# Four work banks in rotation for the gate's projection and all other sums of the feed-forward steps

## The chip, the cores and the metric

The kernel runs on one core of one Trainium2 chip. The time is that of one whole execution on the device in microseconds (us); several executions are timed and their median is given. The trace comes from one further execution under the hardware profiler, whose own time and span are given beside the others.

## What is computed

The reference is one block on an input of 8 sequences of 1024 tokens with 512 features: a state-space layer with a gate, a residual sum and layer norm, then a feed-forward layer with quantised weights, a residual sum and layer norm. Cut to what matters:

```
x_and_z = x @ W_in + b_in                 # 512 -> 2*1024; the second half is the gate z
x_conv  = causal conv of 4 taps over x_proj, per channel
h_t     = tanh(x_conv_t @ A + h_(t-1))    # 16 states, one after the other in time
y       = sigmoid(z) * (h @ C.T + Dp * x_conv)
x1      = layernorm(x + y @ W_out + b_out)
n       = layernorm(x1) * ln_gamma + ln_beta
f       = silu(n @ w1 + b1)               # 512 -> 2048, w1 and w2 with a scale
x2      = x1 + 0.5 * (f @ w2 + b2)        # per group of 128 rows
out     = layernorm(x2)
```

## The kernel before

The 1024 time positions are cut into 16 chunks of 64, so a chunk has 8 x 64 = 512 tokens, the free size of every large matmul (128x512). The chunks go through a software pipeline of rounds. In round r TensorE (PE) works on the x projection of chunk r (`R.f`), on gate, state read-out and output projection of chunk r-1 (`R.m`), on the feed-forward of chunk r-2 (`R.b`) and turns the result of chunk r-3 (`R.d`) back. Rounds 2 to 15, fourteen in all, run the same `body`; `first_rounds` and `last_rounds` fill and drain the pipeline. Every engine has its program written out in order, and semaphores tie the engines together; nothing is scheduled at run time.

The feed-forward part of a round has 18 steps (`STEPS`), s = 0 to 17. In step s PE computes the first product of 128 hidden features, four sums `fc1(s, g)`, one for each group of weight scales, and, two steps behind, the second product `fc2(s-2, m)`, m = 0 to 3. Both are a pair of matmuls (high and low half of the right side): L1546 and L1547 for fc1, L1556 and L1557 for fc2. Between them stand the pieces of the other work:
- the gate's projection `z(e, k)`, e = 0 to 7: one sum of 128 gate features over four quarters k, each quarter three matmuls (L1424 to L1426 into `work`). z(0) stands in step 0, z(1) in step 1, z(e) in step 2e-1, its quarters between the products;
- the output projection `out(e, t)` (L1424 to L1426 into `acc`), in the even steps from 4 on;
- the state read-out `ch(e)`, one matmul (L1623), at the end of step 0 and of each odd step;
- `u` (L1575) at the end of step 8 and `select` (L1588) in step 9.

All sums except `out` go to four PSUM banks, `work0` to `work3`. z has `work3` for itself (`ZBANK`); the others take `work0` to `work2` in strict turn (`BANK`, `n % 3` over `ORDER`). Before PE writes a bank it waits, by `bank_before`, until the reader of the bank's previous content is done. The readers: for fc1(s,0) ACT (L594), for fc1(s,1..3) VectorE (DVE, L1049); for fc2(k,0..1) DVE (L1069; L1060 for k = 0), for fc2(k,2..3) ACT (L625; L616 for k = 0), except that from k = 12 on DVE reads m = 2 too; for ch(e) DVE (L1088); for z(e) ACT's tanh (L670), which stands in ACT's queue at the end of the same odd step, behind the reads of fc2 and, in steps 8 to 11, behind one normalisation of x1 (L563); tanh(1) stands in step 2 behind the read of fc1(2,0). silu is computed by ACT (L607, L608), its low half by POOL (L1321), and fc2(k,0) waits for both halves.

Of the kernel before, what the change touches and what calls it, by code (L numbers as in the profile page):

```python
# [36 lines left out]
ACT = mybir.ActivationFunctionType  # L37
# [11 lines left out]
LAST = CHUNKS - 1  # L49
# [85 lines left out]
def step_products(s, i):

    return [("fc1", (s, i))] * (s < KF) + [("fc2", (s - LAG, i))] * (s >= LAG) \
        + [("select", 0)] * (s == STEP_SEL and i == 1)


def small_products(s):

    names = [("ch", 0)] if s == 0 else []
    if s % 2 == 1 and s < 2 * KE - 1:
        names.append(("ch", (s + 1) // 2))
    if s == STEP_U:
        names.append(("u", 0))
    return names
# [31 lines left out]
def seq_block_kernel(nc, xT_d, x_d, win_d, wout_d, q1_d, q2_d, par_d, bout_d, b2_d, a_d, ct_d,  # L180
                     selu_d, selh_d, ident_d, out_d):
    ctx = ExitStack()
    with ctx:
# [57 lines left out]
        ZBANK, H_BANK = 3, 2  # L241
        CH_FIRST = (0, 1, 3)
        Z_LAST = (3, 0) * (KE // 2)
        XP_BANK = (3, 0, 3, 0, 3, 0, 0, 3)
# [285 lines left out]
        def _(act):  # L530
# [890 lines left out]
        def _(pe):  # L1421
# [74 lines left out]
            def reader(R, kind, n):  # L1496

                if kind == "fc1" and R.has_b:
                    s, g = n
                    return (s_a0, nth(R.b, KF, s + 1)) if g == 0 else (s_acc, nth(R.b, 3 * KF, 3 * s + g))  # L1500
                if kind == "fc2" and R.has_b:
                    return (s_zd, nth(R.b, N_ZDVE, n_zdve(*n))) if on_dve(*n) else (s_za, nth(R.b, N_ZACT, n_zact(*n)))
                if kind == "ch" and R.has_m:
                    return s_v, nth(R.m, 8, n + 1)
                if kind == "u" and R.has_f:
                    return s_upart, nth(R.f, 1, 1)
                if kind == "select" and R.has_f:
# [12 lines left out]
            def tail_reader(c, kind, n):  # L1520
# [134 lines left out]
            def body(R):  # L1655

                for e in range(KE):
# [20 lines left out]
                for i in range(4):  # L1678
                    products(R, 0, i)
                if R.has_m:  # L1680
                    for k in range(KD):
                        z_proj(R, 0, k)
                    ch_step(R, 0)

                for e in range(1, KE + 1):
                    for i in range(4):
                        if e == 1:
                            products(R, 1, i)
                            if R.has_m and i > 0:
                                z_proj(R, 1, i - 1)  # L1690
                        if R.has_m and 1 < e < KE:
                            z_proj(R, e, i)
                        if R.has_m and e == KE and i > 0:
                            out_step(R, KE - 2, i - 1)
                        if e > 1:
                            products(R, 2 * e - 1, i)
                        if R.has_f and 2 * e - 1 == STEP_SEL and i == 1:
                            u_select(R.f, bank(R.f, "select", 0), bank_before(R, "select", 0))
                    if R.has_m and e == 1:
                        z_proj(R, 1, KD - 1)  # L1700
                    if R.has_m and e < KE:
                        ch_step(R, e)
                    for i in range(4):
                        if R.has_m and 2 <= e < KE:
                            out_step(R, e - 2, i)
                        if R.has_m and e == KE and i < 3:
                            out_step(R, KE - 2 + (i + 3) // 4, (i + 3) % 4)
                        products(R, 2 * e, i)
                    if R.has_f and 2 * e == STEP_U:
                        u_proj(R.f, bank(R.f, "u", 0), bank_before(R, "u", 0))  # L1710

                for i in range(4):
                    if R.has_m and i < 2:
                        out_step(R, KE - 1, i + 2)
                    products(R, STEPS - 1, i)
# [170 lines left out]
```

## Time and profile before

| | |
|---|---|
| time, median of 3 | 2140.45 us (2139.52 to 2140.49) |
| profiled execution, its own time | 2140.25 us |
| its span | 2138.5 us |
| mean granted TensorE clock | 0.995 |
| busy: PE, DVE, ACT, POOL | 98%, 82%, 75%, 53% |

The span is the time from the first to the last instruction. Busy is the share of it in which an engine executes something; PE's matmuls overlap in the records (one lasts 0.38 us, the next starts 0.216 us after it), so that a short wait does not show as idle time of PE. The matmul of a sum that has to wait starts late, and that is read from the starts in the timeline. Times in the rows below are from the start of the span; they are of the seventh of the fourteen rounds, whose feed-forward steps begin at 916.69: step 1 at 921.55, step 2 at 926.08, step 4 at 936.91, step 5 at 943.40, step 8 at 962.71, step 10 at 977.72, step 12 at 990.37, step 14 at 1002.77, step 15 at 1008.81, step 16 at 1014.92.

### The profile page before, as it was taken

Reading aid. Unit: us, or ns where it says so; the run is one execution under the profiler, and the core shown is the slowest. Engines: PE = TensorE matmul, PEld = TensorE weight load, DVE = VectorE, ACT = ScalarE, POOL = GpSimd, SP = SyncE. Lnnn points to the kernel's source line nnn. Section 1 sums busy time; section 2 is a strip of 40 time slices with the busy share of each in tenths; the row PEclk is TensorE's granted clock in tenths of the full one; section 3 lists DMA queues with packets and bytes.
Section 4 is the critical chain, followed back from the end, with each engine's and each line's share of the span. In section 5 each row is a group of like instructions: output and inputs, shape, how many; then the busy total and the mean of one; then the engine's idle time right before and its main releaser. Section 6 shows DMA issues by size and latency. Waiting matters only on the chain.

```text
span 2138.5 us, 32353 instructions
## 1 busy us (share of the span) xinstructions
PE 2085.4 (98%) x10262; PEld 909.8 (43%) x10262; DVE 1763.1 (82%) x2808; ACT 1612.6 (75%) x3207; POOL 1124.8 (53%) x912
## 2 busy tenths in 40 slices
PE   8899999999999999999999999999999999999896
PEld 3344444444444444444444444444444444444332
DVE  8777887978878788887888879788787888876887
ACT  5777868787787877878778687877878778786576
POOL 0427366362754627556373663627546275563767
PEclk9999999999999999999999999999999999999999
DMA  6400001010000100001000010100001000010001
GB/s 217 148 11 13 28 21 40 1 50 11 30 31 1 50 11 30 30 21 41 1 31 30 20 40 1 51 11 29 31 1 50 11 30 30 21 40 1 21 1 40
DMA packets 15355, 68.19 MB, mean 32 GB/s; under 512 B 1952, under 2 KB 3616, under 8 KB 9936
## 3 DMA queue, kind: packets, MB, share of 16 engines
q1 hardware_dynamic: 15184, 66.10, 8.8%
q8 instruction: 83, 1.36, 0.3%
q14 instruction: 88, 0.72, 0.1%
HBM read 49.32 MB, written 16.78 MB: 31 GB/s over the span
## 4 chain that ended last, share of the span: by engine, by line
PE 78%; DVE 9%; issue 7%; ACT 2%; POOL 2%; DMA 1%; DVEq 0%; SPq 0%; ACTq 0%; POOLq 0%
PE work L1424 9%; PE work L1425 9%; PE work L1426 9%; PE work L1556 9%; PE work L1546 8%; PE work L1557 8%; PE work L1547 8%; PE acc L1424 4%; PE acc L1425 4%; PE acc L1426 4%; DVE ffn_tmp L1049 3%; PE acc L1480 1%; PE work L1575 1%; DVE zT L1069 1%; PE work L1493 1%
## 5 line engine op out<-in xcount | busy, mean ns | idle before, releaser
L1049 DVE SCALAR_TENSOR_TENSOR ffn_tmp<-work,par,ffn_tmp 128x512 f32<-128x512 f32 x768 | 573.5, 747 | 157.3 <-PE work L1547 126.4
L1330 POOL TENSOR_TENSOR zT<-zT,tmp 128x512 f32<-128x512 f32 x419 | 555.6, 1335 | 150.7 <-ACT tmp L625 147.3
L1321 POOL TENSOR_TENSOR f_ring<-ffn_tmp,f_ring 128x512 f16<-128x512 f32 x256 | 296.6, 1159 | 466.2 <-ACT f_ring L608 465.9
L1069 DVE SCALAR_TENSOR_TENSOR zT<-work,par,zT 128x512 f32<-128x512 f32 x541 | 401.5, 745 | 135.4 <-PE work L1557 134.6
L625 ACT ACTIVATE tmp<-work,par 128x512 f32<-128x512 f32 x419 | 286.0, 684 | 242.2 <-PE work L1557 239.0
L1556 PE MATMUL work<-f_ring,q 128*128 128x512 f16 x1024 | 390.2, 381 | 11.7 <-DVE zT L1069 2.3
L1557 PE MATMUL work<-f_ring,q 128*128 128x512 f16 x1024 | 388.6, 379 | 0.0
L1424 PE MATMUL work<-xT_ring,win 128*128 128x512 f16 x992 | 376.5, 380 | 2.9 <-issue 1.9
L1425 PE MATMUL work<-xT_ring,win 128*128 128x512 f16 x992 | 376.0, 379 | 0.0
L1426 PE MATMUL work<-xT_ring,win 128*128 128x512 f16 x992 | 376.0, 379 | 0.0
L1546 PE MATMUL work<-nT,q 128*128 128x512 f16 x960 | 365.3, 381 | 9.9 <-DVE ffn_tmp L1049 4.3
L1547 PE MATMUL work<-nT,q 128*128 128x512 f16 x960 | 364.3, 379 | 0.0
L652 ACT ACTIVATE h_sb<-h_sb,u_sb 128x1 f32<-128x1 f32 x1024 | 299.8, 293 | 27.8
L594 ACT ACTIVATE ffn_tmp<-work,par 128x512 f32<-128x512 f32 x256 | 198.0, 773 | 65.0 <-PE work L1547 63.7
L1340 POOL TENSOR_TENSOR y_ring<-gy,y_ring 128x512 f16<-128x512 f32 x128 | 148.5, 1160 | 184.9 <-DVE y_ring L1102 184.9
L1424 PE MATMUL acc<-wout,y_ring 128*128 128x512 f16 x512 | 194.8, 380 | 3.6 <-POOL y_ring L1340 3.4
L1425 PE MATMUL acc<-wout,y_ring 128*128 128x512 f16 x512 | 194.8, 380 | 0.0
L1426 PE MATMUL acc<-wout,y_ring 128*128 128x512 f16 x512 | 194.8, 380 | 0.0
L983 DVE SCALAR_TENSOR_TENSOR conv_acc<-xp,par,conv_acc 128x512 f32<-128x512 f32 x256 | 188.6, 780 | 0.0
L1556 PEld LDWEIGHTS work<-f_ring,q 128*128 128x128 f16 x1024 | 99.7, 97 | 205.6 <-DVE ffn_tmp L1049 41.6
L1546 PEld LDWEIGHTS work<-nT,q 128*128 128x128 f16 x960 | 93.8, 98 | 161.1 <-DVE gy L1088 15.1
L607 ACT ACTIVATE ffn_tmp<-ffn_tmp 128x512 f32<-128x512 f32 x256 | 159.3, 622 | 0.4 <-DVE ffn_tmp L1049 0.4
(138 smaller groups left out, 2715.4 us busy)
## 6 DMA issues: line engine op xcount, KB each, us to landing
xr<-x_dram SPq DMA_DIRECT2D x15, 1024.0 KB, 4.8
out_dram<-x1b SPq DMA_DIRECT2D x15, 1024.0 KB, 3.8
conv_acc<-xT_dram SPq DMA_DIRECT2D x28, 512.0 KB, 3.7
x1b<-q_dram SPq DMA_DIRECT2D x4, 1024.0 KB, 5.1
ffn_tmp<-q_dram SPq DMA_DIRECT2D x4, 1024.0 KB, 4.8
ffn_tmp<-win_dram SPq DMA_DIRECT2D x2, 1024.0 KB, 9.0
xr<-xT_dram SPq DMA_DIRECT2D x2, 512.0 KB, 5.1
x1b<-win_dram SPq DMA_DIRECT2D x2, 512.0 KB, 6.2
```

The source lines that it names most:

```text
L652: nc.scalar.activation(h_sb[:, t + 1:t + 2], h_sb[:, t:t + 1], ACT.Tanh, bias=u_sb[:, t:t + 1]).then_inc(s_h, 1)
L1049: nc.vector.scalar_tensor_tensor(fa[:, s % 2, :], bank(c, "fc1", (s, g))[:, :], col(COL_S1 + KD * s + g), fa[:, s % 2, :], ALU.mult, ALU.a ...
L1069: nc.vector.scalar_tensor_tensor(zT[:, m, :], src[:, :], scale, zT[:, m, :], ALU.mult, ALU.add).then_inc(s_zd, 1)
L1321: nc.gpsimd.tensor_tensor(f_ring[:, q, 1, :], fs[:, s % 2, :], f_ring[:, q, 0, :], ALU.subtract).then_inc(s_flo, 1)
L1330: nc.gpsimd.tensor_tensor(zT[:, m, :], zT[:, m, :], tmp[:, m - 2, :], ALU.add).then_inc(s_zp, 1)
L1424: nc.tensor.matmul(out, lhs_hi, rhs_hi, start=start, stop=False)
L1425: nc.tensor.matmul(out, lhs_hi, rhs_lo, start=False, stop=False)
L1426: return nc.tensor.matmul(out, lhs_lo, rhs_hi, start=False, stop=stop)
L1546: nc.tensor.matmul(out, w, nT_of(c)[:, 0, g, :], start=True, stop=False)
L1547: nc.tensor.matmul(out, w, nT_of(c)[:, 1, g, :], start=False, stop=True).then_inc(s_p1, 1)
L1556: nc.tensor.matmul(out, w, f_ring[:, q, 0, :], start=True, stop=False)
L1557: nc.tensor.matmul(out, w, f_ring[:, q, 1, :], start=False, stop=True).then_inc(s_p2, 1)
```

## The change

The strict turn over three banks and the bank of its own for z go. `give_banks` walks once through the order of the steps (`STEP_ORDER`), counts matmuls, and gives each sum the one of all four banks for which it noted the earliest free time: 7 matmuls behind the end of a sum, 10 behind the end of a z. A z keeps its bank over its four quarters. `z_proj` and the tanh take the bank from this table and wait by `bank_before`. The four sums fc2(15, m) get fixed banks (`LAST_BANKS`), so that the next round's first x projection, in `work3`, waits for VectorE's read of fc2(15,0). The loops of `body` are written anew over `step_order`; the order of PE's work stays, except that in step 16 out(7,2) goes ahead of fc2(14,3) and in step 17 out(7,3) ahead of fc2(15,0). The other engines' orders stay.

```
-ORDER = [item for s in range(STEPS) for item in
-         [item for i in range(KD) for item in step_products(s, i)] + small_products(s)]
-BANK = {item: n % 3 for n, item in enumerate(ORDER)}
...
+UNITS = {"fc1": 2, "fc2": 2, "z": 3, "out": 3, "ch": 1, "u": 9, "select": 2}
+
+
+def give_banks():
+
+    free, bank, at = [0, 1, 2, 10], {}, 0
+    for kind, n in [item for items in STEP_ORDER for item in items]:
+        at += UNITS[kind]
+        if kind == "out" or (kind == "z" and n[1] < KD - 1 and ("z", n[0]) in bank):
+            continue
+        item = (kind, n[0] if kind == "z" else n)
+        if item not in bank:
+            bank[item] = LAST_BANKS[n[1]] if kind == "fc2" and n[0] == KF - 1 else min(range(4), key=lambda b: free[b])
+        free[bank[item]] = at + (10 if kind == "z" else 7)
+        if kind == "z" and n[1] < KD - 1:
+            free[bank[item]] = 10 ** 6
+    return bank
+
+
+LAST_BANKS = (3, 0, 1, 2)
+BANK = give_banks()
+ORDER = list(BANK)
...
-                nc.scalar.activation(gth[:, :], work[ZBANK][:, :], ACT.Tanh,
+                nc.scalar.activation(gth[:, :], bank(c, "z", e)[:, :], ACT.Tanh,
...
+                elif e == 0 and R.has_d:
+                    pe.wait_ge(s_zd, nth(R.d, N_ZDVE, n_zdve(KF - 1, LAST_BANKS.index(XP_BANK[0]))))
...
+                if kind == "z":
+                    return s_th, nth(R.m, 8, n + 1)
...
             def z_proj(R, e, k):
                 if k == 0:
-                    if e >= 1:
-                        pe.wait_ge(s_th, nth(R.m, 8, e))
-                    elif R.has_f:
-                        pe.wait_ge(s_xp, nth(R.f, 8, 8))
-                    else:
-                        if ran(R.b):
-                            pe.wait_ge(s_th, nth(R.b, 8, 8))
-                mm = in_proj(work[ZBANK][:, :], R.slot_m, KE + e, k)
+                    pe.wait_ge(*bank_before(R, "z", e))
+                mm = in_proj(bank(R.m, "z", e)[:, :], R.slot_m, KE + e, k)
...
             def z_proj_last(e):
                 if e == 0:
-                    pe.wait_ge(s_th, nth(LAST - 1, 8, 8))
+                    pe.wait_ge(s_zd, nth(LAST - 2, N_ZDVE, n_zdve(KF - 1, LAST_BANKS.index(Z_LAST[0]))))
```

What this does to PE's order is shown at two places. The names in brackets are the semaphores waited for: `gate_tanh` is ACT's tanh of z, `v_ready` DVE's read of ch, `fc1_group0` ACT's and `fc1_groups` DVE's reads of fc1, `fc2_read_act` and `fc2_read_dve` the reads of fc2. The first place is the beginning of step 8 on PE, before: ch(4), out(2,0), fc1(8,0), fc2(6,0). The even steps 4, 10, 12 and 14 begin in the same form.

```order
L1623 MATMUL work0<-h3,ct3 128x512 [waits fc2_read_act]
L1424 MATMUL acc0<-wout,y_ring 128x512 [waits y_lo,y_hi_act]
L1425 MATMUL acc0<-wout,y_ring 128x512
L1426 MATMUL acc0<-wout,y_ring 128x512
L1546 MATMUL work1<-nT,q1 128x512 [waits fc1_groups]
L1547 MATMUL work1<-nT,q1 128x512
L1556 MATMUL work2<-f_ring,q2 128x512 [waits fc2_read_act,silu_lo,silu_hi]
```

The same instructions of the change:

```order
L1649 MATMUL work1<-h3,ct3 128x512 [waits fc2_read_act]
L1453 MATMUL acc0<-wout,y_ring 128x512 [waits y_lo,y_hi_act]
L1454 MATMUL acc0<-wout,y_ring 128x512
L1455 MATMUL acc0<-wout,y_ring 128x512
L1578 MATMUL work3<-nT,q1 128x512 [waits fc1_groups]
L1579 MATMUL work3<-nT,q1 128x512
L1588 MATMUL work2<-f_ring,q2 128x512 [waits gate_tanh,silu_lo,silu_hi]
```

No row has moved; fc2(6,0) has the bank in which z(4) was summed in step 7, and waits for its tanh. The second place is in steps 1 and 2 on PE, before: first z(1,0) and fc1(1,2), then from fc1(2,0) on.

```order
L1424 MATMUL work3<-xT_ring,win 128x512 [waits gate_tanh]
L1425 MATMUL work3<-xT_ring,win 128x512
L1426 MATMUL work3<-xT_ring,win 128x512
L1546 MATMUL work1<-nT,q1 128x512 [waits v_ready]
...
L1546 MATMUL work1<-nT,q1 128x512 [waits fc1_groups]
L1547 MATMUL work1<-nT,q1 128x512
L1556 MATMUL work2<-f_ring,q2 128x512 [waits fc1_groups,silu_lo,silu_hi]
L1557 MATMUL work2<-f_ring,q2 128x512
L1546 MATMUL work0<-nT,q1 128x512 [waits v_ready]
L1547 MATMUL work0<-nT,q1 128x512
L1556 MATMUL work1<-f_ring,q2 128x512 [waits fc1_group0]
```

And the same of the change:

```order
L1453 MATMUL work1<-xT_ring,win 128x512 [waits v_ready]
L1454 MATMUL work1<-xT_ring,win 128x512
L1455 MATMUL work1<-xT_ring,win 128x512
L1578 MATMUL work2<-nT,q1 128x512 [waits fc1_group0]
...
L1578 MATMUL work2<-nT,q1 128x512 [waits fc1_groups]
L1579 MATMUL work2<-nT,q1 128x512
L1588 MATMUL work3<-f_ring,q2 128x512 [waits fc1_groups,silu_lo,silu_hi]
L1589 MATMUL work3<-f_ring,q2 128x512
L1578 MATMUL work0<-nT,q1 128x512 [waits v_ready]
L1579 MATMUL work0<-nT,q1 128x512
L1588 MATMUL work1<-f_ring,q2 128x512 [waits gate_tanh]
```

Here z(1) takes the bank of ch(0) and waits for DVE's read of it, and fc2(0,1) takes the bank of z(1).

## Rows read from the trace of the kernel before

**Rows 1.** The page, part 4: shares of the chain that ended last, by engine

```profile
PE 78%; DVE 9%; issue 7%; ACT 2%; POOL 2%; DMA 1%; DVEq 0%; SPq 0%; ACTq 0%; POOLq 0%
```

**Rows 2.** Busy by stretch: stretch, length, busy (instructions) of PE, PEld, DVE, ACT, POOL, clock, DMA

```profile
905.43:1035.29 129.86, 129.10 (x642) 56.92 (x641) 108.47 (x175) 100.04 (x201) 69.32 (x56) 1.00 0.07 25
```

**Rows 3.** Timeline, PE, steps 2 and 15: start, length, engine, line, operation

```profile
927.15 0.39 PE L1546 MATMUL work<-nT,q 128*128 128x512 f16 x1
...
1012.97 0.39 PE L1556 MATMUL work<-f_ring,q 128*128 128x512 f16 x1
```

**Rows 4.** Timeline, PE and ACT, end of step 9 and step 10

```profile
977.29 0.38 PE L1557 MATMUL work<-f_ring,q 128*128 128x512 f16 x1
...
977.71 0.69 ACT L625 ACTIVATE tmp<-work,par 128x512 f32<-128x512 f32 x1 [0.82 <-PE work L1557]
...
978.29 0.80 ACT L563 ACTIVATE x1b<-xr,nmr,rstd 128x512 f32<-128x512 f32 x1
...
978.80 0.38 PE L1556 MATMUL work<-f_ring,q 128*128 128x512 f16 x1
...
979.00 0.67 ACT L670 ACTIVATE gth<-work,par 128x512 f32<-128x512 f32 x1
...
980.39 0.39 PE L1556 MATMUL work<-f_ring,q 128*128 128x512 f16 x1
```

**Rows 5.** Timeline, DVE and PE, steps 4 and 5

```profile
936.47 0.75 DVE L1049 SCALAR_TENSOR_TENSOR ffn_tmp<-work,par,ffn_tmp 128x512 f32<-128x512 f32 x1 [0.76 <-PE work L1547]
...
946.79 0.73 DVE L1049 SCALAR_TENSOR_TENSOR ffn_tmp<-work,par,ffn_tmp 128x512 f32<-128x512 f32 x1
...
947.58 0.39 PE L1556 MATMUL work<-f_ring,q 128*128 128x512 f16 x1
```

**Rows 6.** Timeline, DVE and PE, beginning of step 15

```profile
1008.58 0.75 DVE L1049 SCALAR_TENSOR_TENSOR ffn_tmp<-work,par,ffn_tmp 128x512 f32<-128x512 f32 x1
...
1009.48 0.38 PE L1556 MATMUL work<-f_ring,q 128*128 128x512 f16 x1
```

**Rows 7.** Timeline, ACT and PE, beginning of step 4

```profile
937.49 0.68 ACT L670 ACTIVATE gth<-work,par 128x512 f32<-128x512 f32 x1
...
937.99 0.38 PE L1556 MATMUL work<-f_ring,q 128*128 128x512 f16 x1
```

**Rows 8.** Timeline, DVE and PE, step 8; L987 ends a convolution

```profile
964.42 0.75 DVE L1069 SCALAR_TENSOR_TENSOR zT<-work,par,zT 128x512 f32<-128x512 f32 x1
...
968.33 0.74 DVE L987 SCALAR_TENSOR_TENSOR xp<-xp,par,conv_acc 128x512 f32<-128x512 f32 x1
...
969.13 1.07 PE L1575 MATMUL work<-xp,a_sb 128*32 128x512 f32 x8
```

**Rows 9.** Timeline, DVE, PE and ACT, steps 1 to 3

```profile
921.90 0.73 DVE L1088 SCALAR_TENSOR_TENSOR gy<-xc,par,work 128x512 f32<-128x512 f32 x1
...
922.41 0.38 PE L1424 MATMUL work<-xT_ring,win 128*128 128x512 f16 x1
...
927.39 0.68 ACT L670 ACTIVATE gth<-work,par 128x512 f32<-128x512 f32 x1
...
930.70 0.78 ACT L616 ACTIVATE zT<-work,b_sc,par 128x512 f32<-128x512 f32 x1
...
932.41 0.77 ACT L594 ACTIVATE ffn_tmp<-work,par 128x512 f32<-128x512 f32 x1
...
933.24 0.39 PE L1556 MATMUL work<-f_ring,q 128*128 128x512 f16 x1
```

**Rows 10.** Timeline, PE and POOL, steps 14 to 16

```profile
1007.95 0.38 PE L1546 MATMUL work<-nT,q 128*128 128x512 f16 x1
...
1014.01 1.16 POOL L1321 TENSOR_TENSOR f_ring<-ffn_tmp,f_ring 128x512 f16<-128x512 f32 x1
...
1015.57 0.38 PE L1556 MATMUL work<-f_ring,q 128*128 128x512 f16 x1
```

**Rows 11.** Busy by stretch, columns as in rows 2, while the pipeline drains

```profile
2030.00:2040.00 10.00, 8.21 (x37) 3.99 (x37) 6.03 (x10) 7.15 (x11) 6.45 (x6) 0.83 0.00 1
```

More of the change, by code:

```diff
@@ L132, in n_zadd @@
     return sum(not on_dve(*q, c) for q in FC2[KD:KD * k + m + 1])
[L135 to L148, printed above, removed]
-ORDER = [item for s in range(STEPS) for item in
-         [item for i in range(KD) for item in step_products(s, i)] + small_products(s)]
@@ L154, with out_at @@
-BANK = {item: n % 3 for n, item in enumerate(ORDER)}
+Z_BEFORE = {(2 * e - 1, i): ((e, i),) for e in range(2, KE) for i in range(KD)}
+Z_AFTER = {(0, 3): tuple((0, k) for k in range(KD)), (1, 1): ((1, 0),), (1, 2): ((1, 1),), (1, 3): ((1, 2), (1, 3))}
+CH_AT = {0: 0, **{2 * e - 1: e for e in range(1, KE)}}
+def out_at(s, i):
+    at = 4 * (s // 2 - 2) + i if s % 2 == 0 else -1
+    if s > 2 * KE - 2:
+        at = 4 * (KE - 2) + 4 * (s - 2 * KE + 1) + i - 1
+    first, end = (0, 4 * (KE - 2)) if s <= 2 * KE - 2 else (4 * (KE - 2), 4 * KE)
+    return (at // 4, at % 4) if first <= at < end else None
@@ new lines, in step_order @@
+def step_order(s):
+    items = []
+    for i in range(KD):
+        items += [("z", q) for q in Z_BEFORE.get((s, i), ())]
+        items += [("out", out_at(s, i))] * (out_at(s, i) is not None)
+        items += [("fc1", (s, i))] * (s < KF) + [("fc2", (s - LAG, i))] * (s >= LAG)
+        items += [("z", q) for q in Z_AFTER.get((s, i), ())]
+        items += [("select", 0)] * (s == STEP_SEL and i == 1)
+    return items + [("ch", CH_AT.get(s))] * (s in CH_AT) + [("u", 0)] * (s == STEP_U)
+STEP_ORDER = [step_order(s) for s in range(STEPS)]
@@ L240, in seq_block_kernel @@
         work = [ctx.enter_context(nc.psum_tensor(f"work{n}", [P, 512], F32)) for n in range(4)]
-        ZBANK, H_BANK = 3, 2
+        H_BANK = 2
         CH_FIRST = (0, 1, 3)
@@ L1463, in x_proj @@
                     pe.wait_ge(s_xp, nth(R.f, 8, before[-1] + 1))
-                elif XP_BANK[e] == ZBANK:
-                    if ran(R.b):
-                        pe.wait_ge(s_th, nth(R.b, 8, 8))
+                elif e == 0 and R.has_d:
+                    pe.wait_ge(s_zd, nth(R.d, N_ZDVE, n_zdve(KF - 1, LAST_BANKS.index(XP_BANK[0]))))
+                elif e == 0:
+                    pe.wait_ge(s_th, nth(R.b, 8, 8))
                 for k in range(KD):
@@ L1514, in bank_before @@
                         return reader(R, *other)
-                if BANK[item] == 0:
-                    return s_xp, nth(R.f, 8, XP_BANK.index(0, 4) + 2)
+                if BANK[item] in XP_BANK:
+                    return s_xp, nth(R.f, 8, KE - XP_BANK[::-1].index(BANK[item]))
                 return s_nt, nth(R.b, 4, 4)
@@ L1606, in z_proj @@
                 if k == 0:
-                    if e >= 1:
-                        pe.wait_ge(s_th, nth(R.m, 8, e))
-                    elif R.has_f:
-                        pe.wait_ge(s_xp, nth(R.f, 8, 8))
-                    else:
-                        if ran(R.b):
-                            pe.wait_ge(s_th, nth(R.b, 8, 8))
-                mm = in_proj(work[ZBANK][:, :], R.slot_m, KE + e, k)
+                    pe.wait_ge(*bank_before(R, "z", e))
+                mm = in_proj(bank(R.m, "z", e)[:, :], R.slot_m, KE + e, k)
                 if k == KD - 1:
@@ L1677, in body @@
                             norm_T(R.b, k)
[L1678 to L1697, printed above, removed]
-                            u_select(R.f, bank(R.f, "select", 0), bank_before(R, "select", 0))
[L1699 to L1709, printed above, removed]
@@ new lines, in body @@
+                for s in range(STEPS):
+                    for i in range(KD):
+                        for e, k in Z_BEFORE.get((s, i), ()):
+                            z_proj(R, e, k)
+                        if out_at(s, i):
+                            out_step(R, *out_at(s, i))
+                        products(R, s, i)
+                        for e, k in Z_AFTER.get((s, i), ()):
+                            z_proj(R, e, k)
+                        if s == STEP_SEL and i == 1:
+                            u_select(R.f, bank(R.f, "select", 0), bank_before(R, "select", 0))
+                    if s in CH_AT:
+                        ch_step(R, CH_AT[s])
+                    if s == STEP_U:
@@ L1710, in body @@
                         u_proj(R.f, bank(R.f, "u", 0), bank_before(R, "u", 0))
[L1712 to L1715, printed above, removed]
             def first_rounds():
```

## The prediction

> **What bounds the kernel now.** I read the page first: in the chain of work that ended last TensorE has 78% and VectorE 9% [rows 1], so PE's order is what to follow, and time is lost where PE waits. The busy view of one round [rows 2] gives the unit: 129.86 us, PE busy in 129.10 of it, clock granted 1.00. Busy hides short waits, because matmuls overlap. So next comes the timeline of one round, comparing starts: two matmuls of 512 columns that wait for nothing start 0.216 us apart, a pair of one sum takes 0.43, a quarter of a gate projection (three matmuls) 0.65. Fourteen rounds are alike (period 129.3 to 129.9 us), so a term per round counts 14 times.
>
> Going through a round by starts, I find 13 places behind step 0 where a sum begins late because its bank was still being read, first the one at 927.15, last the one at 1012.97 [rows 3]. They come to 2.8 us a round. That is the most that a better choice of banks can return: 14 x 2.8 = 39 us.
>
> **The change, part by part.** No instruction is added or removed; only the bank of each sum, and with it the semaphore that PE waits for, plus one swap of a product and an output quarter in steps 16 and 17. What counts is, for each sum, when the bank's previous content has been read, against when PE arrives. Reading times stand in the trace, since the orders on ACT, VectorE and POOL stay.
>
> Before, z had a bank of its own: z(e) is complete at the end of an odd step, the next z starts a step and more later, so ACT could be late with its tanh at no cost. Now the bank of z(e) goes to fc2(2e-2,0), the second sum of the even step. That is the place to look.
>
> *Step 10.* fc2(7,3)'s second matmul starts at 977.29, ACT's read of it at 977.71, and behind it in ACT's queue stand the x1 normalisation at 978.29 and only then tanh(5), 979.00 to 979.67 [rows 4]. PE wants fc2(8,0) at 978.80. How long after a reader's end does PE start? With one semaphore 0.06: VectorE ends at 946.79 + 0.73 = 947.52, PE starts at 947.58 [rows 5]. fc2(k,0) waits for three (bank and both halves of silu): there VectorE ends at 1008.58 + 0.75 = 1009.33 and PE starts at 1009.48, 0.15 later [rows 6]. So fc2(8,0) starts at 979.82, 1.02 late. The stall at 980.39 (0.09, for ACT's fc1 read) [rows 4] goes, as PE now comes later: net **+0.93**. ACT's chain starts at a product that PE delivers (0.82 idle before it [rows 4]), so nothing drifts away from PE and the loss stays.
>
> Trace analysis, a page of the Trainium skill, says in "Identifying Dependency Chains" that instructions that wait on several engines may have EventSemaphore instructions put ahead of them. That is how I read the 0.15; were the added wait free, the sum below would be 5 us smaller.
>
> *Step 12* is the same picture with the third normalisation: **+0.93**.
>
> *Steps 8 and 14* have no normalisation between: the pattern is that of step 4, where tanh(2) runs 937.49 to 938.17 and fc2(2,0) starts at 937.99 [rows 7], so 938.17 + 0.15 gives +0.33; I take 0.32. In step 8 the removed stall (0.15, at fc2(6,3)) buys nothing: the u product behind it waits for the last convolution, which ends at 968.33 + 0.73 and releases it at 969.13 [rows 8], and VectorE's work there hangs on fc2(6,0) (it reads it at 964.42, just when it is ready) and moves with it. **+0.32** each.
>
> *Steps 4 and 5.* The same +0.32 at fc2(2,0), and stalls of 0.18, 0.02 and 0.22 go. But VectorE runs without a gap from 936.47, and fc2(3,2) in step 5 waits for its operation of 946.79 in the old and the new plan alike [rows 5]. Whatever PE gains or loses before that point ends there: **0**. In the first of the 14 rounds VectorE has less to do and it is +0.3.
>
> *Steps 1 to 3.* z(1,0) moves to the bank of ch(0), whose reader runs 921.90 to 922.63; PE wants it at 922.41: +0.28 [rows 9]. fc2(0,1) moves to the bank of z(1); tanh(1) ends at 928.07, so it starts at 928.13, and fc2(0,2) two pairs behind at 928.99. ACT reads fc2(0,2) 0.63 later, and behind stand y_hi, the read of fc2(0,3) (at 930.70 now, then about 930.82) and 1.71 behind that the fc1 read at 932.41, for which fc2(1,1) waits (933.24) before and after [rows 9]. The three stalls of step 2 are thus removed for nothing: +0.12. Together **+0.40**.
>
> *Steps 15 and 16.* Three stalls go: 0.24 at 1009.48 [rows 6], 0.25, and 0.22 at 1012.97 [rows 3]. Next late is fc2(14,0), which needs silu's low half from POOL, 1014.01 to 1015.17; POOL's chain starts at VectorE's operation of 1008.58, that is at the product fc1(14,3) of 1007.95, ahead of the removed stalls. So PE can start fc2(14,0) at 1015.32, not 0.7 but 0.25 before the 1015.57 of now [rows 10]: **-0.25**. The swap in steps 16 and 17 moves only which of two ready things goes first, and the next round's first sum, which now waits for VectorE's read of fc2(15,0), comes 1.7 us behind it against 1.4 needed: 0. In step 11 the stall at fc2(9,1) waits for the same reader before and after: 0. The tail's one changed wait is long fulfilled: 0.
>
> Sum per round: 0.40 + 0 + 0.32 + 0.93 + 0.93 + 0.32 - 0.25 = **+2.65 us**; 14 rounds give +37. The profiled execution took 2140.25 us in all, beside the median of 2140.45, so the same base: **2177 us**, 1.7% slower. A change within 0.2% (4 us) could not be told from none.
>
> Bounds of the unsure terms, per round: the 0.15 could be 0.06 in four places (-0.36); steps 1 to 3 lie between 0.28 and 0.6; steps 4 and 5 between -0.1 and +0.3, as VectorE's unbroken run may start to slip; the POOL bound may give way and return the whole 0.7 (-0.45). All low: 1.6, that is +23 us; all high: 3.2, +45.
>
> **Rivals.**
> *The banks do what rotation is for (faster).* Place: fc2(8,0) and its like. If ACT has read z by the time PE comes, the 2.8 us of stalls go and 2140 - 39 = 2101 us is the floor. It decides at the 2.15 us (ten matmuls) that the planner allows for z; the trace has 979.67 as the end of a tanh whose bank is wanted at 978.80 [rows 4]. For this case speaks only that ACT has gaps elsewhere. Chance 0.04. Trace analysis of the Trainium skill (section "Matmuls") has independent groups rotate through different PSUM banks so that evacuation overlaps the next matmuls; by that rule alone four banks beat three and this rival would hold.
>
> *Gains and losses cancel.* If about 2.6 us of stalls were truly returned beside the new waits, the sum would be 0 and the time 2140. Against it: VectorE without a gap in steps 4 and 5 and POOL in step 16 take the gains back. Chance 0.03. Half way, with the new waits of steps 10 and 12 but most of the old ones gone for good: +15 us, 2155. Chance 0.08.
>
> *The clock falls.* PE stands for 1.02 us twice a round. The one stretch behind the start where idle time took the clock to 0.83 is 2030 to 2040, with PE busy in 8.21 of 10 us [rows 11]; a round with the new waits stays above 95%. A 3.4 us stretch at half clock costs 1.7 us; once per round that is +24, 2201 us. Chance 0.05. TensorE: Matmul & The Clock Gate, a page of the Trainium skill, has under "A second HAM failure mode: psum-queue depth-cycling" that short idles between matmul groups make the clock oscillate; by it this case would come true.
>
> **The numbers.** The forecast's case has 0.80. The range 2160 to 2189 takes in its bounds and leaves out the rest. Faster 0.04, within 0.2% 0.03, slower 0.93.
>
> **What would show it.** In the profile after: ACT's tanh as the releaser of PE at fc2(8,0) and fc2(10,0), 14 times each, with about 1.2 us between matmul starts; 0.5 us at fc2(6,0), fc2(12,0) and fc2(0,1); no gaps at fc2(13,0), fc1(15,2), but one of 0.4 at fc2(14,0) from POOL; fc2(3,2) unmoved against step 4's start; a round of 132.5 us. Wrong it would be if ACT's tanh came earlier than now, or if the wait for its semaphore were not the one that PE needs.

## The result, and the profile after

| | median, us | range, us |
|---|---|---|
| before | 2139.98 | 2138.46 to 2140.49 (4 runs) |
| after | 2174.98 | 2172.83 to 2177.99 (4 runs) |
| after / before | 1.016 | 95% interval 1.0146 to 1.0174 |

The change makes the kernel 1.6% slower; 2177 had been forecast. The profiled execution took 2175.56 us with a span of 2173.8, 35.3 more than before, at a mean granted clock of 0.995 as before.

The lines of after stand 29 below those of before on the other engines (L1049 is now L1078, L1069 L1098, L987 L1016, L563 L592, L625 L654, L670 L699, L1321 L1350, L1330 L1359) and in z and out of TensorE (L1424 to L1426 are now L1453 to L1455), and 32 in fc1, fc2 and u (L1546 is L1578, L1556 L1588, L1575 L1607). First the page of the profile of after: the chain that ended last by engine, and from the costliest groups the first matmul of fc2 with what ended the idle time before it.

```profile
PE 76%; issue 7%; ACT 7%; DVE 6%; POOL 2%; DMA 1%; ACTq 0%; DVEq 0%; SPq 0%; POOLq 0%
...
L1588 PE MATMUL work<-f_ring,q 128*128 128x512 f16 x1024 | 388.9, 380 | 50.7 <-ACT gth L699 35.4
```

ACT has grown from 2% of the chain to 7% [rows 1], and 35.4 us of idle time in front of fc2 are put down to one line, the tanh. The busy view of the seventh round, which answers to [rows 2]:

```profile
933.76:1066.03 132.27, 128.82 (x642) 57.23 (x641) 108.29 (x174) 100.31 (x201) 69.89 (x56) 1.00 0.07 25
```

A round takes 132.27 instead of 129.86, with as much work in it and a clock of 1.00: 2.41 more, 14 times, is 34 us. Next TensorE's and ACT's timelines in step 10, which answer to [rows 4]:

```profile
996.16 0.38 PE L1579 MATMUL work<-nT,q 128*128 128x512 f16 x1
997.39 0.38 PE L1588 MATMUL work<-f_ring,q 128*128 128x512 f16 x1 [0.85 <-ACT gth L699]
...
995.28 0.69 ACT L654 ACTIVATE tmp<-work,par 128x512 f32<-128x512 f32 x1 [0.82 <-PE work L1589]
995.87 0.80 ACT L592 ACTIVATE x1b<-xr,nmr,rstd 128x512 f32<-128x512 f32 x1
996.57 0.67 ACT L699 ACTIVATE gth<-work,par 128x512 f32<-128x512 f32 x1
```

ACT's three operations stand as before. The tanh ends at 996.57 + 0.67 = 997.24, fc2(8,0) starts 0.15 later, 1.23 after the matmul ahead of it where 0.216 is the distance without a wait. Step 12 looks the same (1009.73, then 1010.96). The short form is seen in step 4, which answers to [rows 7], and again in steps 8 (981.55) and 14 (1023.57):

```profile
955.23 0.38 PE L1579 MATMUL work<-nT,q 128*128 128x512 f16 x1
955.76 0.38 PE L1588 MATMUL work<-f_ring,q 128*128 128x512 f16 x1 [0.15 <-ACT gth L699]
```

### The profile page after: what moved, and what is told of

It reads as the page before. It is cut to its first block, busy times and chain, and to the rows that moved or that the text cites. A ratio compares the mean times of both kernels' runs of the same rounds, so it can differ in the third digit from the quotient of the medians.

```text
span 2173.8 us, 32353 instructions
## 1 busy us (share of the span) xinstructions
PE 2081.9 (96%) x10262; PEld 913.4 (42%) x10262; DVE 1760.8 (81%) x2808; ACT 1615.7 (74%) x3207; POOL 1132.0 (52%) x912
## 4 chain that ended last, share of the span: by engine, by line
PE 76%; issue 7%; ACT 7%; DVE 6%; POOL 2%; DMA 1%; ACTq 0%; DVEq 0%; SPq 0%; POOLq 0%
PE work L1588 10%; PE work L1589 9%; PE work L1453 8%; PE work L1455 8%; PE work L1454 8%; PE work L1578 7%; PE work L1579 7%; PE acc L1453 4%; PE acc L1455 4%; PE acc L1454 4%; DVE ffn_tmp L1078 2%; ACT gth L699 2%; ACT x1b L592 1%; PE acc L1510 1%; PE work L1607 1%
## 5 line engine op out<-in xcount | busy, mean ns | idle before, releaser
L1078 DVE SCALAR_TENSOR_TENSOR ffn_tmp<-work,par,ffn_tmp 128x512 f32<-128x512 f32 x768 | 574.2, 748 | 154.4 <-PE work L1579 116.3
L1359 POOL TENSOR_TENSOR zT<-zT,tmp 128x512 f32<-128x512 f32 x419 | 562.0, 1350 | 138.4 <-ACT tmp L654 134.4
L1350 POOL TENSOR_TENSOR f_ring<-ffn_tmp,f_ring 128x512 f16<-128x512 f32 x256 | 296.8, 1160 | 470.6 <-ACT f_ring L637 470.3
L1098 DVE SCALAR_TENSOR_TENSOR zT<-work,par,zT 128x512 f32<-128x512 f32 x541 | 400.3, 745 | 171.1 <-PE work L1589 170.9
L654 ACT ACTIVATE tmp<-work,par 128x512 f32<-128x512 f32 x419 | 286.6, 685 | 259.0 <-PE work L1589 255.8
L1588 PE MATMUL work<-f_ring,q 128*128 128x512 f16 x1024 | 388.9, 380 | 50.7 <-ACT gth L699 35.4
L1453 PE MATMUL work<-xT_ring,win 128*128 128x512 f16 x992 | 376.8, 380 | 5.6 <-issue 1.7
L1455 PE MATMUL work<-xT_ring,win 128*128 128x512 f16 x992 | 376.0, 379 | 0.0
L1578 PE MATMUL work<-nT,q 128*128 128x512 f16 x960 | 364.1, 379 | 7.0 <-DVE ffn_tmp L1078 4.3
L1588 PEld LDWEIGHTS work<-f_ring,q 128*128 128x128 f16 x1024 | 99.6, 97 | 240.2 <-issue 81.5
L1453 PE MATMUL acc<-wout,y_ring 128*128 128x512 f16 x512 | 195.1, 381 | 3.7 <-POOL y_ring L1369 3.4
L1455 PE MATMUL acc<-wout,y_ring 128*128 128x512 f16 x512 | 195.1, 381 | 0.0
L637 ACT ACTIVATE f_ring<-ffn_tmp 128x512 f16<-128x512 f32 x256 | 158.9, 621 | 0.0
```

The source lines that it names most:

```text
L1078: nc.vector.scalar_tensor_tensor(fa[:, s % 2, :], bank(c, "fc1", (s, g))[:, :], col(COL_S1 + KD * s + g), fa[:, s % 2, :], ALU.mult, ALU.a ...
L1098: nc.vector.scalar_tensor_tensor(zT[:, m, :], src[:, :], scale, zT[:, m, :], ALU.mult, ALU.add).then_inc(s_zd, 1)
L1350: nc.gpsimd.tensor_tensor(f_ring[:, q, 1, :], fs[:, s % 2, :], f_ring[:, q, 0, :], ALU.subtract).then_inc(s_flo, 1)
L1359: nc.gpsimd.tensor_tensor(zT[:, m, :], zT[:, m, :], tmp[:, m - 2, :], ALU.add).then_inc(s_zp, 1)
L1453: nc.tensor.matmul(out, lhs_hi, rhs_hi, start=start, stop=False)
L1455: return nc.tensor.matmul(out, lhs_lo, rhs_hi, start=False, stop=stop)
```

## Experiments

The kernel before, timed beside them, took 2141.47 us (experiments 1 to 4), 2141.57 (5 to 8), 2140.89 (9 to 11) and 2140.54 (12). "A round" is the distance between the starts of fc1(0,0) in the trace.

**1. z(5) and z(6) reckoned free later.** The banks of these two go to fc2(8,1) and fc2(10,1) instead of fc2(8,0) and fc2(10,0). The sums behind them are dealt out anew (53 of the 146 sums stand in another bank), but z(1), z(2), z(4) and z(7) hand theirs to the same sums as in the change, and the order of the work is the same.

```
-        free[bank[item]] = at + (10 if kind == "z" else 7)
+        free[bank[item]] = at + ((16 if n[0] in (5, 6) else 10) if kind == "z" else 7)
```

> The change with one number other: the table notes z(5) and z(6) as free 16 matmuls behind their end, not 10, so that fc2(8,0) and fc2(10,0) get other banks; z(1), z(2), z(4) and z(7) keep theirs. My theory (the loss is made where a sum takes the bank of a z whose tanh is not done): both gaps of 1.2 us and the stalls of 0.09 behind them go, 2.40 - 0.93 - 0.92 - 0.17 = 0.4 us a round above the kernel before, 2146 us (2141 to 2150). Rival (the new order of banks or the longer lists of waits as such cost time, whoever reads z): hardly any gain over the change, 2165 us or more.

Measured: 2146.67, 1.0030 of before (1.0018 to 1.0041). fc2(8,0) and fc2(10,0) start without a wait, and a round takes 130.24 instead of 132.27: 14 x 2.03 = 28 of the 35 us are back. The other new waits (0.54 at fc2(0,1), 0.32 each in steps 4, 8 and 14) are still there.

**2. The normalisation of x1 behind the tanh.** Banks as after; ACT's order in steps 8 to 11 is changed.

```
-                    if R.has_b and STEP_X1B <= s < STEP_X1B + TT:
-                        x1_apply(R.b, s - STEP_X1B)
...
                     if R.has_m and (s == 0 or (s % 2 == 1 and 1 < s < 2 * KE - 1)):
                         gate_tanh(R.m, (s + 1) // 2)
+                    if R.has_b and STEP_X1B <= s < STEP_X1B + TT:
+                        x1_apply(R.b, s - STEP_X1B)
```

> The change, with ACT's normalisation of x1 put behind the tanh in steps 8 to 11; banks as in the change. My theory: in steps 9 and 11 the tanh starts right behind the read of fc2, so that fc2(8,0) and fc2(10,0) wait 0.32 instead of 1.02: 1.4 us less a round, 2155 us (2151 to 2160). Rival (ACT is full in steps 9 to 12 and hands the same delay on through its read of fc1): 2170 or more.

Measured: 2156.88, 1.0072 (1.0057 to 1.0088); a round 130.86. In ACT's and TensorE's timelines of step 10 the tanh now stands directly behind the read of fc2(7,3), and fc2(8,0) is 0.53 behind its predecessor, like steps 4, 8 and 14:

```profile
986.54 0.69 ACT L654 ACTIVATE tmp<-work,par 128x512 f32<-128x512 f32 x1 [0.82 <-PE work L1589]
987.13 0.68 ACT L699 ACTIVATE gth<-work,par 128x512 f32<-128x512 f32 x1
...
987.95 0.38 PE L1588 MATMUL work<-f_ring,q 128*128 128x512 f16 x1 [0.15 <-ACT gth L699]
```

**3. The wait for the bank ahead of the waits for silu.** Three semaphores are waited for at fc2(k,0); only their order in the code changes.

```
+                pe.wait_ge(*before)
                 if m == 0:
                     pe.wait_ge(s_fhi, nth(c, KF, k + 1))
                     pe.wait_ge(s_flo, nth(c, KF, k + 1))
-                pe.wait_ge(*before)
```

> The change, with the wait for the bank written ahead of the two waits for silu in fc2, so that the bank's semaphore is the one carried by the weight load itself, and the other two by the instruction ahead of it. If the 0.15 us from a reader's end to PE's start comes from a late semaphore in the instruction ahead, the gaps at fc2(6,0), (8,0), (10,0) and (12,0) shrink by 0.09 each: 3 to 5 us, 2171 (2169 to 2173). If three semaphores cost the same in any order, 2175 and the same gaps.

Measured: 2171.14, 1.0144 (1.0130 to 1.0158). TensorE in step 10; the tanh there runs from 994.89 to 995.57, and fc2(8,0) follows it by 0.06, no longer 0.15:

```profile
995.63 0.39 PE L1588 MATMUL work<-f_ring,q 128*128 128x512 f16 x1 [0.77 <-ACT gth L699]
```

So the 0.15 belongs to a wait that comes last by time but was not the first coded. fc2(14,0), which waits for POOL's half, got later in turn (0.63 behind its predecessor instead of 0.59): POOL's semaphore, coded second of the three in the change, is now the third, and TensorE starts 0.15 behind POOL's end instead of 0.10.

**4. All z reckoned free 13 behind them.**

```
-        free[bank[item]] = at + (10 if kind == "z" else 7)
+        free[bank[item]] = at + (13 if kind == "z" else 7)
```

> The change with every z noted as free 13 matmuls behind its end. By the times of the trace before, no fc2 then takes a bank whose tanh is not done; only z(1,0) still waits for the read of ch(0) (0.28). My theory: steps 1 to 3 gain 0.2, steps 4 and 5 nothing (VectorE), steps 10 and 12 0.08 each, step 16 0.25 (POOL): 0.6 us a round less than the kernel before, 2131 (2128 to 2136). Rival A (rotation returns all 2.8 us of stalls): 2101. Rival B (nothing comes through, as VectorE and ACT bound the steps): 2140.

Measured: 2145.38, 1.0022 (1.0012 to 1.0032), 14 us over what I expected. The waits for the tanh are gone, but a new one stands in step 5, and it is not for a z: fc2(3,0) waits 0.99 for VectorE's read of fc1(4,3). TensorE, VectorE and POOL there, in this kernel:

```profile
945.71 0.38 PE L1579 MATMUL work<-nT,q 128*128 128x512 f16 x1
946.92 0.38 PE L1588 MATMUL work<-f_ring,q 128*128 128x512 f16 x1 [0.83 <-DVE ffn_tmp L1078]
...
944.34 1.78 DVE L1016 SCALAR_TENSOR_TENSOR xp<-xp,par,conv_acc 128x512 f32<-128x512 f32 x1
946.04 0.74 DVE L1078 SCALAR_TENSOR_TENSOR ffn_tmp<-work,par,ffn_tmp 128x512 f32<-128x512 f32 x1
...
944.30 1.26 POOL L1359 TENSOR_TENSOR zT<-zT,tmp 128x512 f32<-128x512 f32 x1 [0.30 <-ACT tmp L654]
```

A convolution step of VectorE took 1.78 us instead of 0.73. It came up at 944.34, 0.04 after a POOL addition had begun. The same place in the kernel before:

```profile
942.63 0.73 DVE L987 SCALAR_TENSOR_TENSOR xp<-xp,par,conv_acc 128x512 f32<-128x512 f32 x1
...
942.86 3.33 POOL L1330 TENSOR_TENSOR zT<-zT,tmp 128x512 f32<-128x512 f32 x2 [0.55 <-ACT tmp L625]
```

There VectorE was 0.23 ahead, kept its 0.73, and POOL was the one that took long: 3.33 for two additions, of which one alone takes 1.26. Which operations can be stopped is seen from the durations over all executions of a line (ns, shortest/median/longest); in the kernel before, VectorE's addition of fc1, which reads PSUM, and its last convolution step, which reads two operands in SBUF:

```profile
L1049 DVE SCALAR_TENSOR_TENSOR ffn_tmp<-work,par,ffn_tmp x768: 730/750/754, 139.5 to 2118.1; 128x512 f32<-128x512 f32 x192
...
L987 DVE SCALAR_TENSOR_TENSOR xp<-xp,par,conv_acc x128: 734/746/2378, 19.6 to 1877.4; 128x512 f32<-128x512 f32 x128
```

All 768 of the first lie within 24 ns, though 506 of them began while POOL was at work. That agrees with the Trainium skill's page SBUF — State Buffer, section "Who interferes with whom": VectorE and GpSimd share a port pair as an exclusive lock, a VectorE instruction with two SBUF inputs contends with a GpSimd instruction that reads SBUF, one with at most one SBUF input and outside the 2-port modes doesn't, and "Issue order, not op shape, decides who blocks". One SBUF input is no safe sign here: the first step of each convolution (L978, a TENSOR_SCALAR that reads SBUF alone) takes 0.53 to 0.55 in before while POOL is idle, and 0.74 at 949.98, with 0.45 left of a POOL addition. The next experiments test what hangs on it.

**5 and 6. The same with step 4's convolution steps moved on VectorE**, behind fc1(4,3) (5) or one place earlier (6); banks as in 4.

Experiment 5:

```
-    return [(q // 8, q // 2 % 4, q % 2) for q in range(a, a + n) if i == first + q - a]
+    return [(q // 8, q // 2 % 4, q % 2) for q in range(a, a + n) if i == (3 if s == 4 else first + q - a)]
```

Experiment 6:

```
-    first = KD - n - (s == STEP_U)
+    first = KD - n - (s in (4, STEP_U))
```

> As e4_z_13 (every projection sum reckoned free 13 units after it instead of 10), with the two convolution steps that DVE runs in step 4 both put behind the additions of fc1(4,3), instead of ahead of fc1(4,3) and behind it. In e4_z_13's trace the first of them took 1.78 us instead of 0.73 because it came up 0.04 us after a POOL addition had begun, fc1(4,3)'s sum was read that much late, and fc2(3,0) waited 0.93 us more than before for the bank in each full round. Theory (DVE operations with two SBUF inputs stand still for a POOL operation that has begun, operations that read PSUM don't): the stop may remain, but nothing urgent stands behind it, the 0.93 us go, 13 rounds times 0.93 = 12 us less than e4_z_13: 2133, and if a third of it comes back in step 5, 2137. Rival A (the bank of fc1(4,3) is late for another reason, the order by 13 units itself): as e4_z_13, 2145.

> As e4_z_13, with the same two convolution steps of step 4 each put one place earlier on DVE (behind fc1(4,1) and fc1(4,2)). Theory: by e4_z_13's trace the first of them would then come up at 943.02, inside the POOL operation that runs from 942.85 to 944.01, and stand still for about 1.0 us, with fc1(4,2)'s read behind it: nothing is won against e4_z_13, 2145 to 2150 us. Rival A (what costs time in e4_z_13 is only that DVE's queue is 0.7 us too long ahead of fc1(4,3), and work moved ahead into slack shortens it): 2133 us.

Measured: 5 is 2146.02, 1.0021 (1.0012 to 1.0030); 6 is 2144.02, 1.0009 (1.0000 to 1.0018). In 5 the sum missed; 6 came out a little below its range of 2145 to 2150, and did not win what room alone would have given (2133). In 5 fc1(4,3) was read in time, as the theory says, but the time is that of the rival, though not for the rival's reason: all of the loss moved to fc1(5,2), which waits for the bank of fc2(3,0). VectorE in 5 (L1049 is L1020 of before, a small operation of a layer norm):

```profile
943.94 2.52 DVE L1016 SCALAR_TENSOR_TENSOR xp<-xp,par,conv_acc 128x512 f32<-128x512 f32 x2
946.38 1.22 DVE L1049 SCALAR_TENSOR_TENSOR nmr<-mv,rstd 128x4 f32<-128x4 f32 x1
947.52 0.74 DVE L1098 SCALAR_TENSOR_TENSOR zT<-work,par,zT 128x512 f32<-128x512 f32 x1
```

Both convolution steps were stopped (2.52 for the two), the small operation behind them too, and fc1(5,2) waits 1.15 for the read of fc2(3,0) that begins at 947.52. In 6 the first step came up at 943.75, not at 943.02 as I had it (an addition of fc2(2,1) stands ahead of it), was 0.89 long, and fc1(4,2) and fc1(4,3) were both read late (waits of 0.43 and 0.68): together a little more than the 0.99 in 4, but other waits behind them are shorter, and the time is a little less than in 4. VectorE has no slack in steps 4 and 5, so moving a stopped operation within them moves the wait.

**7. z in bank 3 alone again, the others by which comes free first over three banks.**

```
-        if item not in bank:
-            bank[item] = LAST_BANKS[n[1]] if kind == "fc2" and n[0] == KF - 1 else min(range(4), key=lambda b: free[b])
+        if item not in bank and kind == "z":
+            bank[item] = 3
+        elif item not in bank:
+            bank[item] = min(range(3), key=lambda b: free[b])
...
```

With z's own bank the two waits that the change had moved, of the x projection and of the last round's z(0), are for the tanh again, and the fixed banks of fc2(15, m) go. The new order of steps 16 and 17 stays.

> The changed kernel with the projection sums z put back into bank 3 alone, and the other sums in three banks by which comes free first (the rule of the change, not the fixed rotation). Theory (all of the loss is that sums of the feed-forward steps were given to a bank whose z is read late, by DVE after its additions or by ACT behind a tanh): as the kernel before, 2140 us, plus or minus 2. Rival A (the rule of the earliest bank itself costs, because it departs from the plain rotation): above 2144, up to 2165.

Measured: 2143.14, 1.0010 (1.0001 to 1.0018). Each wait of a round has the length that it had before, to within 12 ns on the mean, save one: fc2(15,3) waits 0.15 for the bank of fc2(15,0), 2 us in all. So the rule of the earliest bank costs about 2 us here (the interval allows 0.2 to 3.9), and the other 33 or so come from z's bank being shared.

**8. Before, with a POOL operation of step 8 cut short.**

```
+                w = 8 if e == 3 and 0 < c < LAST else TOK
-                nc.gpsimd.tensor_tensor(y_ring[:, e % 3, 1, :], gy[:, e % 2, :], y_ring[:, e % 3, 0, :],
+                nc.gpsimd.tensor_tensor(y_ring[:, e % 3, 1, 0:w], gy[:, e % 2, 0:w], y_ring[:, e % 3, 0, 0:w],
```

> The kernel before, with POOL's subtraction that makes the low half of y's part e = 3 cut from 512 columns to 8 in rounds 1 to 14; so the rest of that low half is left as it was, and no order or bank is changed. Theory (in before, the DVE convolution step ahead of fc2_add of step 8 takes 0.93 us instead of 0.75 because it comes up inside this POOL operation, and the product u waits for DVE): 0.18 us a round times 14 = 2.5 us less than before. Rival A (that step is long for another reason, or u does not hang on it): within 1 us of before.

Measured: 2138.83, 0.9988 (0.9979 to 0.9997); a round 129.70 instead of 129.87. The size is right, one detail was not: the convolution step doesn't come up inside the shortened operation but inside the next one, silu's low half, which the shortening lets start earlier. VectorE and POOL in 8, then in before:

```profile
967.37 0.76 DVE L987 SCALAR_TENSOR_TENSOR xp<-xp,par,conv_acc 128x512 f32<-128x512 f32 x1
...
966.43 1.16 POOL L1321 TENSOR_TENSOR f_ring<-ffn_tmp,f_ring 128x512 f16<-128x512 f32 x1 [0.75 <-ACT f_ring L608]
```

```profile
966.82 0.93 DVE L987 SCALAR_TENSOR_TENSOR xp<-xp,par,conv_acc 128x512 f32<-128x512 f32 x1
...
966.04 1.16 POOL L1321 TENSOR_TENSOR f_ring<-ffn_tmp,f_ring 128x512 f16<-128x512 f32 x1
```

POOL ends 0.38 after VectorE's start in before (0.93), 0.22 after it in 8 (0.76).

**9, 10 and 11. Parts on top of 4**: z(0) reckoned free 7 behind it (9), one convolution step moved from step 4 to step 5 (10) or to step 6 (11).

```
9    free[bank[item]] = at + ((7 if n[0] == 0 else 13) if kind == "z" else 7)
10   CONV_A = {4: 1, 5: 3, 6: 2, 7: 2, 8: 2}
11   CONV_A = {4: 1, 5: 2, 6: 3, 7: 2, 8: 2}
```

> As e4_z_13, but the projection sum z(0) is reckoned free 7 units after it, so that z(1) goes into bank 3, which z(0) leaves early, and not into the bank of ch(0). In e4_z_13 z(1,0) waited 0.49 us instead of 0.22, so 0.27 a round comes off there. Theory A (the stop of the convolution step in step 4 depends on 0.04 us of phase between DVE and POOL): DVE's and POOL's queues come to step 4 in the same order and nearly the same phase, as DVE has worked without a pause since step 3; the stop stays, 14 times 0.27 = 3.8 us less than e4_z_13, 2141.6. Theory B (the phase moves and DVE's step starts first, as in before): its 0.93 a round goes too, 2130.

> As e4_z_13, with one of the two convolution steps of step 4 moved on into step 5 (1, 3, 2, 2, 2 steps in the steps 4 to 8, instead of 2 each). Theory: fc1(4,3) is no longer behind a convolution step, the wait of fc2(3,0) for its bank (0.93 a round more than before) goes, and as DVE has 0.7 to 1.8 us less ahead of fc2_add(3,0) than with both behind fc1(4,3) (e5), at most 0.4 of it comes back in fc1(5,2): 0.5 to 0.9 a round less than e4_z_13, 2133 to 2139, likeliest 2136. Rival (DVE has no room at all in steps 4 and 5, each stop moves on to the next sum): as e4_z_13, 2145.

> As e10, with the convolution step moved on by two steps into step 6 (1, 2, 3, 2, 2). In the traces so far step 6 has no wait of TensorE on DVE apart from the output products, so the theory gives the whole 0.93 a round back and no new wait in step 5: 2133. Rival: a third convolution step in step 6 starts inside a POOL operation and is 1 us long itself, so that fc2(4,2)'s or fc2(4,3)'s bank comes late: 2139 to 2145.

Measured: 9 is 2141.47, 1.0005 (0.9996 to 1.0014), a round 130.01; 10 is 2136.56, 0.9981 (0.9972 to 0.9990); 11 is 2143.65, 1.0014 (1.0006 to 1.0023). In 9 the convolution step took 1.79 again, theory A. In 10 (a round of 129.56) TensorE is 1.38 ahead of 4 at fc2(3,2), and waits of 0.41 at fc2(3,3) and 0.21 at fc1(6,1) take nearly half of it again. In 11 steps 4 and 5 have no such wait, but with three convolution steps in step 6 one of them met a POOL addition, as the rival had it, and fc2(5,0) waits 1.17. VectorE, POOL and TensorE in 11:

```profile
958.34 1.76 DVE L1012 SCALAR_TENSOR_TENSOR conv_acc<-xp,par,conv_acc 128x512 f32<-128x512 f32 x1
...
958.29 2.94 POOL L1359 TENSOR_TENSOR zT<-zT,tmp 128x512 f32<-128x512 f32 x2 [0.82 <-ACT tmp L654]
...
960.91 0.38 PE L1588 MATMUL work<-f_ring,q 128*128 128x512 f16 x1 [1.01 <-DVE ffn_tmp L1078]
```

Three times (4, 9, 11) an operation that came up 0.02 to 0.05 behind POOL's was 1.76 to 1.79 long.

**12. 9 and 10 together, with the order of two groups of waits changed.** The edits of 9 and 10; in fc1 the bank's wait goes first, in fc2 the wait for POOL's half of silu goes ahead of that for ACT's. The edit of 3 is not in it: in fc2 the bank's wait still stands last.

```
             def fc1(c, s, g, before):
+                pe.wait_ge(*before)
...
-                pe.wait_ge(*before)
...
             def fc2(c, k, m, before):
                 if m == 0:
+                    pe.wait_ge(s_flo, nth(c, KF, k + 1))
                     pe.wait_ge(s_fhi, nth(c, KF, k + 1))
-                    pe.wait_ge(s_flo, nth(c, KF, k + 1))
                 pe.wait_ge(*before)
```

> Three parts together: projection sums reckoned free 13 units after them and z(0) 7 (as e9), one of step 4's convolution steps moved into step 5 (as e10), and TensorE's wait for the bank coded ahead of the waits for ACT's and POOL's operands in the first product of each step, where the bank is the one that comes last less often (of the kind of e3, which took 0.27 a round off the changed kernel). Theory (the parts add up as they did one by one): e10's 2136.6 less 0.27 a round for z(1,0) less 0.18 a round for the waits, 14 times 0.45 = 6.3, so 2130 us. Rival (e9 and e10 don't add up, as the phase of DVE and POOL in step 5 is another one): 2134 to 2140.

Measured: 2132.37 (2132.08 to 2133.48), 0.9961 of before (0.9947 to 0.9975), the fastest kernel here. A round takes 129.26, 0.30 less than in 10. Of the 0.45 expected, 0.27 for z(1,0) is there, but of the 0.18 for the order of waits only 0.04. What fc1(0,3) gains (0.09) is lost at z(0,0). The 0.04 is at fc2(14,0), where POOL's semaphore is now the first coded: TensorE starts 0.05 behind POOL's end. POOL and TensorE there:

```profile
1011.35 1.16 POOL L1350 TENSOR_TENSOR f_ring<-ffn_tmp,f_ring 128x512 f16<-128x512 f32 x1
...
1012.56 0.39 PE L1588 MATMUL work<-f_ring,q 128*128 128x512 f16 x1 [0.16 <-POOL f_ring L1350]
```

The same semaphore thus costs 0.05 coded first (12), 0.10 second (the change) and 0.15 third (3).

## Why the prediction held, and where it did not

Measured terms are differences of the distance from fc1(0,0), 916.69 before and 933.72 after.

*Steps 1 to 3*, +0.40 forecast: fc2(1,1) starts at 950.68, 16.96 behind fc1(0,0), against 16.55 [rows 9]: **+0.41**. On the way TensorE was 0.83 behind at fc2(0,1), which is the 0.28 and the 0.54 worked out, got all but 0.10 back with the three old waits, and lost the rest by ACT's read, for which fc2(1,1) waits. The distance at fc2(0,1) is 0.76 and not the 0.5 that was to be seen: a wait of 0.54 on top of 0.216 is 0.76, so the list of signs there did not follow the working.

*Steps 4 and 5*, 0 forecast: fc2(3,2) starts at 965.03, 31.31 behind against 30.89 [rows 5], +0.42 and so **0** for these steps. VectorE's unbroken run takes up both the 0.32 and the removed waits.

*Step 6*, left out of the sum without a reason, though fc2(4,0) takes the bank of z(3): **0**. The tanh there ends at 968.45, and fc2(4,0) starts at 968.93 without a wait, as eight small matmuls (L1656), which step 4 doesn't have, stand ahead of it and bring it 0.64 later.

*Step 8*, +0.32 forecast: **+0.13**. This is the term that was mis-sized. fc2(6,0) is 0.32 late, and VectorE's read of it moves with it, both as forecast. The step from there to u failed ("VectorE's work there hangs on fc2(6,0) and moves with it"): it moved, and got shorter. VectorE, POOL and TensorE after, to be held against [rows 8] and the two rows of before under experiment 8:

```profile
982.18 0.75 DVE L1098 SCALAR_TENSOR_TENSOR zT<-work,par,zT 128x512 f32<-128x512 f32 x1 [0.23 <-PE work L1589]
...
984.58 0.75 DVE L1016 SCALAR_TENSOR_TENSOR xp<-xp,par,conv_acc 128x512 f32<-128x512 f32 x1
...
985.90 0.75 DVE L1016 SCALAR_TENSOR_TENSOR xp<-xp,par,conv_acc 128x512 f32<-128x512 f32 x1
...
983.49 1.17 POOL L1350 TENSOR_TENSOR f_ring<-ffn_tmp,f_ring 128x512 f16<-128x512 f32 x1
...
986.70 1.07 PE L1607 MATMUL work<-xp,a_sb 128*32 128x512 f32 x8
```

POOL's operation hangs on fc1 and did not move; VectorE's, 0.31 later, now comes up 0.08 before its end instead of 0.38, and takes 0.75 and not 0.93. From fc2(6,0)'s read to u it is 4.52 us instead of 4.71. The missing 0.19 is this; experiment 8 takes 0.17 a round out of before alone, by shifting the same two operations against each other.

*Steps 10 and 12*, +0.93 each: **+0.92** each. Experiments 1 and 2 show both parts of it: with another bank both waits go (28 us), and with the tanh ahead of the normalisation each is 0.70 shorter (14 x 1.41 = 20 us; the medians differ by 18).

*Step 14*, +0.32: **+0.31**. *Steps 15 and 16*, -0.25: **-0.29**. fc2(13,0) and fc1(15,2) don't wait any more, and fc2(14,0) waits for POOL. TensorE and POOL there, which answer to [rows 10]:

```profile
1034.42 0.38 PE L1455 MATMUL acc<-wout,y_ring 128*128 128x512 f16 x1
1035.01 0.38 PE L1588 MATMUL work<-f_ring,q 128*128 128x512 f16 x1 [0.21 <-issue]
...
1033.74 1.17 POOL L1350 TENSOR_TENSOR f_ring<-ffn_tmp,f_ring 128x512 f16<-128x512 f32 x1
```

POOL ends at 1034.91 and TensorE starts 0.10 later, where 0.15 had been reckoned; that is the 0.04. Sum: 0.41 + 0 + 0.13 + 0.92 + 0.92 + 0.31 - 0.29 = 2.40, against 2.65 forecast; 0.19 of the 0.25 between them is step 8. 14 x 2.40 = 34. The rest of the 35 us lies outside the fourteen rounds: the first of them begins 2.5 us later in this trace (140.43 against 137.96), and the drain is 1.0 shorter. Of the first the cause stays open; experiment 8, which has before's code up to there, also began 1.5 later.

*The rivals.* The fourth bank did not make it faster: of the 2.8 us of old waits only what steps 15 and 16 return stayed won. (The 2.8 us are right, but in the trace they are the sum of 16 places and not of 13, the smallest 0.02.) The 2101 us of that rival is out of reach of better estimates alone, too: in experiments 4, 9 and 12 the tanh is in time for every bank, and what is late next is VectorE, in steps 3, 5 and 8, and POOL in step 16. *The clock*: 1.00 in the round with two waits of 1.02 us. By the Trainium skill's page TensorE: Matmul & The Clock Gate, section "A second HAM failure mode: psum-queue depth-cycling", short idles between matmul groups would have made it oscillate; in this trace they did not.

*Open:* whether the rest of the loss in steps 5 and 8 goes when POOL's additions of zT or silu's low half are taken out of VectorE's way; it was not tried. Nor was a convolution step moved from step 4 to 5 in the kernel before: 9 is no faster than before, and 12 is, so how much of its 8 us needs the fourth bank is not shown.

## What to carry to other kernels

A bank may be handed on only when the reader of its sum is done by then. Before giving one out by an estimate of when it comes free, read from the trace when its reader ends, for each place in the order: here 10 matmuls for every z sent the late ones to the wrong sums, and 7 for z(0) and 13 for the others brought the kernel back to the time of before. And when a wait is taken from the leading engine, look at the queue of the next one: the same operations in a new phase against POOL cost 1 us more (the 1.78 in 4).

## What was new about the hardware

- A VectorE operation of 128x512 f32 with two SBUF inputs (SCALAR_TENSOR_TENSOR) takes 0.73 to 0.75 alone and 1.76 to 1.79 when it comes up 0.02 to 0.05 behind a POOL addition of 1.26 (4, 9, 11). If VectorE is first, POOL takes the delay: 3.33 for two additions in before. The same VectorE operation with an input in PSUM (L1049, L1069 and L1088 of before) kept 0.73 to 0.75 in every run.
- The stop is as long as what is left of POOL's operation, less about 0.2: 1.22 left cost 1.05 (4), 0.38 left cost 0.18, 0.22 left cost 0.01 to 0.02.
- A small operation is stopped as well: 128x4 (L1020 of before) takes 0.15 to 0.16 while POOL is idle; it took 0.57 with 0.55 left of POOL's operation (6) and 1.22 with 1.20 left (5).
- With three semaphores to wait for, fc2(k,0) starts 0.05 to 0.06 after the last one to come when its wait is coded first, 0.10 when it is coded second, 0.15 when it is coded last. Coding the bank's wait first made the changed kernel 4 us faster.
